# First layer of a four-layer transformer kernel: start-up order, a split maximum, and weight generation on column halves

**Trace summary.** How to read it: one execution, slowest core, us unless ns; L and a number is a source line. 1 busy time by engine, 2 the same in 40 slices (tenths; PEclk the granted TensorE clock), 3 DMA queues, 4 the chain that set the end, 5 groups by cost and what they waited for, 6 DMA issues and landing times. The chain is left out here.

```text
span 907.1 us, 22156 instructions
## 1 busy us (share of the span) xinstructions
PE 832.4 (92%) x9106; PEld 628.5 (69%) x9131; DVE 685.3 (76%) x864; ACT 499.6 (55%) x705; POOL 433.2 (48%) x293
## 2 busy tenths in 40 slices
PE   4789999999999977776899999999999998999996
PEld 3656666666676635665787788878878886777774
DVE  6586786867868896698788888887888866566466
ACT  4544444344535424665876677766867466365451
POOL 6361321313312362477578767777677646441100
PEclk9999999999999998888999999999999999999999
DMA  9414333242433334200000000000000000686781
GB/s 294 132 58 141 94 117 118 94 140 94 118 119 120 114 111 166 88 14 14 2 15 14 13 2 14 14 14 13 2 14 16 13 14 1 156 180 156 183 187 70
DMA packets 59788, 73.47 MB, mean 81 GB/s; under 512 B 20720, under 2 KB 45296, under 8 KB 59120
## 3 DMA queue, kind: packets, MB, share of 16 engines
q1 hardware_dynamic: 59696, 72.15, 29.0%
HBM read 46.57 MB, written 21.36 MB: 75 GB/s over the span
## 5 line engine op out<-in xcount | busy, mean ns | idle before, releaser
L902 ACT ACTIVATE g<-bank 128x512 f32<-128x512 f32 x64 | 38.4, 599 | 139.3 <-PE bank L406 139.2
L404 PE MATMUL bank<-norm_hi,ff_hi 128*128 128x512 f32 x256 | 108.7, 424 | 5.2 <-ACT f_g L1028 3.3
L405 PE MATMUL bank<-norm_lo,ff_hi 128*128 128x512 f32 x256 | 100.3, 392 | 0.0
L406 PE MATMUL bank<-norm_hi,ff_lo 128*128 128x512 f32 x256 | 100.0, 391 | 0.0
L1256 DVE TENSOR_TENSOR h<-bank,g 128x512 f32<-128x512 f32 x64 | 44.2, 691 | 70.4 <-PE bank L406 70.4
L787 POOL TENSOR_TENSOR pT_lo<-pr,pT_hi 128x1024 bf16<-128x1024 f32 x32 | 79.7, 2496 | 28.5 <-ACT pT_hi L1011 28.5
L406 PE MATMUL bank<-norm_hi,k_lo 128*128 128x512 f32 (+1 forms) x256 | 87.4, 341 | 0.0
L1503 DVE TENSOR_TENSOR f_lo<-f_h,f_hi 128x512 fp32r<-128x512 f32 x64 | 71.3, 1114 | 13.7 <-ACT f_hi L1035 13.7
L404 PE MATMUL bank<-norm_hi,k_hi 128*128 128x512 f32 x128 | 62.1, 485 | 4.8 <-DVE up_lo L416 2.4
L1498 DVE TENSOR_TENSOR f_h<-bank,f_g 128x512 f32<-128x512 f32 x64 | 43.8, 684 | 29.8 <-PE bank L406 25.0
L1754 PE MATMUL score<-raw_a,hsd 128*128 128x512 f32 x112 | 60.3, 621 | 5.2 <-ACT raw_b L913 5.2
(11 more groups left out here) (247 smaller groups left out, 2527.1 us busy)
## 6 DMA issues: line engine op xcount, KB each, us to landing
raw_a<-in_genW SPq DMA_DIRECT2D x64, 256.0 KB
generated<-raw_b SPq DMA_DIRECT2D x32, 512.0 KB, 3.1
wd<-generated SPq DMA_DIRECT2D x16, 512.0 KB, 5.8
wu<-generated SPq DMA_DIRECT2D x16, 512.0 KB, 7.1
x<-in_xT SPq DMA_DIRECT2D x8, 512.0 KB, 13.5
vB<-vT SPq DMA_DIRECT2D x64, 64.0 KB, 2.2
out_T<-o SPq DMA_DIRECT2D x16, 256.0 KB, 6.8
raw_a<-in_upT SPq DMA_DIRECT2D x4, 512.0 KB, 7.8
```

The source lines that it names most:

```text
L404: nc.tensor.matmul(out_, w_hi, hi, start=start, stop=False)
L405: nc.tensor.matmul(out_, w_hi, lo, start=False, stop=False)
L406: return nc.tensor.matmul(out_, w_lo, hi, start=False, stop=stop)
L902: nc.scalar.activation(g[:, m % 2], bank[2 * (m % 2)][:], ACT.Gelu).then_inc(g_ready, 1)
```

**Timings so far.**

| what | value |
|---|---|
| time, median of 3 runs | 909.06 us (908.1 to 911.05) |
| profiled execution: own time / span | 908.63 us / 907.1 us |
| TensorE busy, share of span | 832.4 us, 92% |
| VectorE busy | 685.3 us, 76% |
| ScalarE busy | 499.6 us, 55% |
| GpSimd busy | 433.2 us, 48% |
| TensorE busy in tenths, 40 equal slices | 4789999999999977776899999999999998999996 |
| granted TensorE clock, same slices | 9999999999999998888999999999999999999999 |
| DMA traffic | 73.47 MB |

**Computes.**

```python
# layer 0: gated feed-forward with quantized activations and ternary weights
scale = cond @ norm_w.T + 1.0
h = x * (scale[:, None, :] * rsqrt(mean(x * x, -1) + EPS))
val, gate = split(h @ up_w.T, 2, axis=-1)            # 256 -> 2 x 1024
h = val * gelu(gate)
s = 127.0 / clip(max(abs(h), axis=-1), 1e-5)
hq = clip(round(h * s), -128, 127) / s
x = x + hq @ weight_quant(down_w).T
# layer 1: attention and a gated feed-forward, both modulated by cond
# layer 2: per-sequence weights, generated from cond (h_lang)
Wd_b = Wd + ((h_lang @ Wdd.T + bdd) * 0.1).reshape(B, 128, 256)
Wu_b = Wu + ((h_lang @ Wdu.T + bdu) * 0.1).reshape(B, 256, 128)
x = x + relu(x @ Wd_b.T + bd) @ Wu_b.T + bu
# layer 3: layer norm with a conditional shift
```

**Change tried.** The bias terms join the four-byte product: the stationary operand is now 66 rows by 64 columns (condition times 0.1, a row of 0.1, a row of 1), and a step is four products of 256 columns, two on each column half of the array. The base tensors, their arithmetic and their transfers are gone; a generator load is 66 partitions and one column half, and the last chunk uses a third buffer. In the setup, ScalarE reads the first norm before it splits weights, GpSimd makes the low parts of the first four weight tiles, and the second chunk's mean moves behind the setup. The first chunk's maximum is taken in two halves, one inside the first chunk; two steps of the weight rounding move to the second chunk.

```diff
 # setup: SyncE, GpSimd, VectorE
-for h in range(2):
-    for j in range(2):
-        sp.dma_start(cin[h * GSTAGES:(h + 1) * GSTAGES, j], genW[GK - 1 - j, :, h]).then_inc(base_in, 16)
...
+nc.gpsimd.memset(hsd[:, 0:B], 0.1).then_inc(set_pool, 1)
+nc.gpsimd.affine_select(out=hsd[:, 0:B], in_=hsd[:, 0:B], compare_op=ALU.not_equal, fill=1.0,
+                        base=-(COND + 1), pattern=[[0, B]], channel_multiplier=1).then_inc(set_pool, 1)
...
+split_weights(None, None, raw_a[:], up_hi, up_lo, by_tile[0:4], uph_ready, upl_ready, 0, pool)
 norm0.pool_sum(pool, 1)
...
-base_terms(dve, 0)
-base_terms(dve, 1)
-split_weights(None, dve, raw_a[:], up_hi, up_lo, by_tile[0:2], uph_ready, upl_ready)
...
-split_weights(None, dve, raw_a[:], up_hi, up_lo, by_tile[2:4], uph_ready, upl_ready, 2)
 # setup: ScalarE, TensorE
-act.wait_ge(up_in[0], 32)
-split_weights(act, None, raw_a[:], up_hi, up_lo, by_tile[0:2], uph_ready, upl_ready)
 norm0.act_read(act, 0, True)
 norm0.act_root(act, 0)
-split_weights(act, None, raw_a[:], up_hi, up_lo, by_tile[2:4], uph_ready, upl_ready)
+act.wait_ge(up_in[0], 32)
+split_weights(act, None, raw_a[:], up_hi, up_lo, by_tile[0:4], uph_ready, upl_ready)
...
-norm0.act_read(act, 1)      # now behind the first hidden tile
-norm0.act_root(act, 1)
...
-norm0.pe_mean(pe, 1)        # now behind the first hidden tile
 # generator loads
-for h in range(2):
-    sp.dma_start(gin[h * COND:(h + 1) * COND, par], genW[0:COND, s, h]).then_inc(gin_ready[par], 16)
-sp.dma_start(gb[0:6, par], gen_base[:, span(s, GCOLS)]).then_inc(gin_ready[par], 16)
+sp.dma_start(gin[0:GK, half], genW[:, s, :, half * 512:(half + 1) * 512]).then_inc(gin_ready[half], 16)
...
 # layer 0, VectorE: first chunk's maximum, weight rounding
+if "p" in what and "y" not in what and early(c, 2):
+    maximum_rest(0, 0)
...
-if early(c, 1) and m == 0:
-    base_terms(dve, 2)
...
-if early(c, 1) and m == 7:
-    quantize_weights(2)
-    quantize_weights(3)
+if early(c, 1) and m == 3:
+    maximum_part(0, 0)
...
+if "p" in what and "y" not in what and early(c, 2) and m in (2, 3):
+    quantize_weights(m)
 # TensorE: one generation step
-nc.tensor.matmul(to, hsd[:], gin[:, s_par, half], start=True, stop=False)
-nc.tensor.matmul(to, pick[:], gb[:, s_par, half], start=False, stop=True).then_inc(gen_psum, 1)
+for part in range(2):
+    for h_ in range(2):
+        mm = nc.tensor.matmul(to[h_ * B:(h_ + 1) * B, span(part, 256)], hsd[0:GK, 0:B],
+                              source[0:GK, h_, span(part, 256)], start=True, stop=True, tile_position=(0, h_ * B))
+mm.then_inc(gen_psum, 1)
```

More of the change, by code:

```diff
@@ L93, in build @@
         LIN_B, WEIGHT, BIAS, BU, OUT_B, BD = range(6)
-        base3 = nc.dram_tensor("base3", [2, 3, GSTAGES * GCOLS], BF16, kind="Internal").ap()
         hsd = sb(ctx, "hsd", [P, P])
-        pick = sb(ctx, "pick", [P, P], BF16)
         gb = sb(ctx, "gb", [P, 2, GCOLS], BF16)
@@ L101, in build @@
         sel = sb(ctx, "sel", [P, 8, L], BF16)
-        gin = raw_a[:, 2 * GCOLS:4 * GCOLS].rearrange("p (s n) -> p s n", s=2)
+        gin = raw_a[:, 2 * GCOLS:4 * GCOLS].rearrange("p (s h n) -> p s h n", s=2, h=2)
         gout = raw_b[:].rearrange("p (s n) -> p s n", s=2)
@@ L110, in build @@
         cv_dve = sem("cv_dve")
-        c_ready = sem("c_ready")
-        base_in = sem("base_in")
         x_in = [sem("x_in0"), sem("x_in1"), sem("x_in_rest")]
-        base_sent = sem("base_sent")
         gout_sent = [sem("gout_sent0"), sem("gout_sent1")]
@@ L120, in setup @@
             with w:
-                cT = sb(w, "cT", [P, B])
+                cT = sb(w, "cT", [COND, B])
                 cW = place("cW", [COND, 8, D], F32, END_AT)
-                pickf = sb(w, "pickf", [6, P])
                 small_in = sem("small_in")
@@ L144, in _ @@
                         load_up(0)
-                        for dst, src in ((cT[0:COND], condT), (cT[COND:P], condT), (cW[:], condW), (vec[:], vecs), (parity[:], mask)):
+                        for dst, src in ((cT[0:COND], condT), (cW[:], condW), (vec[:], vecs), (parity[:], mask)):
                             sp.dma_start(dst, src).then_inc(small_in, 16)
@@ L155, in _ @@
                         nc.gpsimd.memset(ident[:], 0.0).then_inc(set_pool, 1)
-                        nc.gpsimd.memset(pickf[:], 1.0).then_inc(set_pool, 1)
+                        nc.gpsimd.memset(hsd[:, 0:B], 0.1).then_inc(set_pool, 1)
                         pool.wait_ge(set_pool, 2)
@@ L188, in _ @@
                             nc.vector.memset(tile[:, 1:2], eps / 2).then_inc(set_dve, 1)
-                        nc.vector.memset(hsd[:], 0.0).then_inc(hs_ready, 1)
                         nc.vector.memset(ones[:], 1.0).then_inc(set_dve, 1)
[L191 to L195, removed]
-                        base_terms(dve, 0)
-                        base_terms(dve, 1)
-                        split_weights(None, dve, raw_a[:], up_hi, up_lo, by_tile[0:2], uph_ready, upl_ready)
-                        dve.wait_ge(small_in, 80)
-                        for h in range(2):
-                            at = slice(h * COND, (h + 1) * COND)
-                            nc.vector.tensor_scalar(hsd[at, at], cT[at], 0.1, None, ALU.mult).then_inc(hs_ready, 1)
+                        dve.wait_ge(small_in, 64)
+                        dve.wait_ge(set_pool, 4)
+                        nc.vector.tensor_scalar(hsd[0:COND, 0:B], cT[0:COND], 0.1, None, ALU.mult).then_inc(hs_ready, 1)
                         nc.vector.tensor_tensor(w2[:], vec[:, WEIGHT, :], vec[:, WEIGHT, :], ALU.mult).then_inc(set_dve, 1)
@@ L235, in _ @@
                         norm0.pe_mean(pe, 0, True)
-                        pe.wait_ge(small_in, 80)
+                        pe.wait_ge(small_in, 64)
                         for v in range(8):
@@ L406, in product, with split_weights @@
             return nc.tensor.matmul(out_, w_lo, hi, start=False, stop=stop)
-        def split_weights(act, dve, raw, hi, lo, columns, hi_sem, lo_sem, before=0):
+        def split_weights(act, dve, raw, hi, lo, columns, hi_sem, lo_sem, before=0, pool=None):
             for i, first in enumerate(columns):
@@ L416, in split_weights @@
                     nc.vector.tensor_tensor(lo[to][:, where], raw[:, at], hi[to][:, where].bitcast(F32), ALU.subtract).then_inc(lo_sem, 1)
+                if pool is not None:
+                    pool.wait_ge(hi_sem, before + i + 1)
+                    nc.gpsimd.tensor_tensor(lo[to][:, where], raw[:, at], hi[to][:, where].bitcast(F32), ALU.subtract).then_inc(lo_sem, 1)
         def by_parity(cols):
@@ L466, in build @@
         ys = place("ys", [P, HALVES, T], F32, YS_AT)
-        cin = q[0:2 * GSTAGES].rearrange("p m t -> p (m t)").bitcast(F32).rearrange("p (j n) -> p j n", j=2)
-        cs = ys[0:2 * GSTAGES].rearrange("p h t -> p (h t)")
-        c3 = h[0:2 * GSTAGES, 1, 4:7].rearrange("p m t -> p (m t)").bitcast(BF16).rearrange("p (i n) -> p i n", i=3)
         wsum_ready = sem("l0_wsum")
@@ L474, in build @@
         upl_ready = sem("l0_upl")
[L477 to L487, removed]
         spread_rows = place("spread_rows", [P, 4, P], F32R, DIAG_AT)
@@ L540, in layer0_attention @@
                 y_done = sem("l0_y_done")
-                wround = h[:, 1, 0:4].rearrange("p m t -> p (m t)")
-                gin_ready = [sem("gin_ready0"), sem("gin_ready1")]
+                wround = place("wround", [P, 2048], F32, Q_AT)[:]
+                gin_ready = [sem("gin_ready0"), sem("gin_ready1"), sem("gin_ready2")]
+                gin_more = over(gb, "gin_more", [P, 2, 512], F32)
                 gen_psum = sem("gen_psum")
@@ L672, in _, with load @@
                     def _(sp):
[L674 to L678, removed]
-                        sp.wait_ge(upl_ready, 8)
[L680 to L685, removed]
-                                sp.dma_start(gin[h * COND:(h + 1) * COND, par], genW[0:COND, s, h]).then_inc(gin_ready[par], 16)
-                            sp.dma_start(gb[0:6, par], gen_base[:, span(s, GCOLS)]).then_inc(gin_ready[par], 16)
+                        sp.wait_ge(upl_ready, 8)
+                        def load(s, half):
+                            if not (isinstance(s, int) and s == 0):
+                                sp.wait_ge(gen_psum, s * 2 + half - 1)
+                            sp.dma_start(gin[0:GK, half], genW[:, s, :, half * 512:(half + 1) * 512]).then_inc(gin_ready[half], 16)
                         def send(s, par):
@@ L691, in send, with load_tail @@
                             sp.dma_start(scratch[:, s], gout[:, par]).then_inc(gout_sent[par], 16)
-                        load(0, 0, True)
-                        load(1, 1, True)
+                        load(0, 0)
+                        load(0, 1)
                         sp.dma_start(raw_a[:, 0:2048].rearrange("p (k n) -> p k n", k=2), qkvoT).then_inc(raw_ready, 16)
-                        with sp.Fori(1, GSTAGES // 2, 1) as i:
+                        load(1, 0)
```

(66 more changed lines are left out.)

**After the run.** The kernel needs nearly the same time, 0.49% more.

The changed kernel takes 914.13 us (median of 20 runs, 911.42 to 917.77) against 909.87 us before (20 runs, 907.26 to 914.10). The ratio is 1.0049 with a 95% interval of 1.0035 to 1.0063: it is slower by half a per cent, 4.3 us by the medians and 3 to 6 us by the interval. The profiled execution spans 913.9 us against 907.1 us.

A forecast was written before the change was run, and what follows sets the result against it. The prediction took TensorE as the bound of the first layer from 70 us on. Savings of 1.5 (start), 3.5 (first maximum) and 5.6 us (generation), about 10.5 us, gave 898.5 us, range 888 to 924.

The forecast's parts named there:

- the rival: Generation steps: four-byte products on column halves run one after the other, 1.72 us a step, ending at 940 us; slower given 0.31.
- the mechanism: Generation step: the four products of 256 columns overlap on two column halves, streaming 0.86 us as before.
- the price of the shape: Generation step: changing the array's shape for the column halves was estimated to cost 0.1 us.
- dropping the two-byte product: Generation step: without this product a step falls from 1.07 us, saving 0.1 us a step, 5.6 us over 56 steps.
- The start: Setup: ScalarE reads the first mean product before the weight splits, giving back up to 1.9 us, counted as 1.5.
- The maximum: First chunk's 7.3 us VectorE reduction: half moves into the first chunk, where TensorE's 4.2 us idle shrinks; counted 3.5 us.

**Why the prediction was wrong.**

The main cause is two costs that together outweigh the one part that paid. Each generation step pays about 0.26 us for going to the column halves and back, where the prediction allowed 0.1 us, so a step became longer and not shorter. And the second chunk's mean, moved from the setup into the first chunk, makes the first generated piece 6.75 us late, which the prediction gave no price at all. (A piece is what one of the 64 generation steps makes; the time at which ScalarE starts to copy it out is taken as its time.) The measured 914.1 us lies between the predicted 898.5 us and the 940 us of the rival, but for neither of their reasons.

**Generation: the mechanism held, the price of the shape did not.** The prediction said that products on the two column halves overlap, that a step streams 0.86 us, and that going to the halves and back costs 0.1 us, so that dropping the two-byte product saves 0.1 us a step. The overlap is real: eight records of 0.38 us lie in 1.08 us. But the mis-sized term is the change of shape: the 0.1 us stood on no row, and it measured 0.26. With the step made one product of 512 columns on the whole array, a step held TensorE 0.94 us, and with the same 512 columns on one column half 1.20 us: 0.26 us for the two turns (0.25 us on the average of 54 steps). Dropping the two-byte product did save about what was counted, 0.2 us a step. So a step went from 1.14 to 1.21 us, and 54 steps cost 4.0 us where 5.6 us over 56 steps were to be won. With the step put on the whole array alone, half of its output left out, the kernel took 896.3 us against 914.1 us; of these 18 us, 14.2 fall on the steps. The Trainium skill, "TensorEngine Tiling (Array Packing)", section "Key Properties", says that a change of tiling mode drains TensorE. The trace agrees in that a gap stands at the turn: the first product in the other shape starts 0.32 us after the last one, where products of one shape follow at 0.23 us.

**The start: a read was moved to the front and another into the way.** The prediction counted 1.5 us for reading the first norm ahead of the weight splits. The read did come 2.8 us earlier (9.03 against 11.84 us), but the first product started at 25.27 us where it had started at 25.34 us. The step that failed is the path: that read was not what the setup waited for. In the kernel before, the last work ahead of the setup's barrier was ScalarE's root for the second chunk, and VectorE's norm chain ended 1.4 us earlier:

```profile
15.30 1.58 DVE L304 TENSOR_TENSOR norm_nt<-norm_nt,norm_y 128x512 f32<-128x512 f32 x2
...
22.44 1.22 DVE L396 TENSOR_TENSOR norm_lo<-norm_n,norm_hi 128x1024 fp32r<-128x1024 f32 x1
...
24.41 0.63 ACT L282 ACTIVATE norm_y<-norm_y 128x512 f32<-128x512 f32 x1
```

In the changed kernel that root is gone from the setup, and VectorE's chain ends last, at 24.95 us. It begins when the last small transfer is in, at 12.1 us (13.9 before), and runs slower from there: two multiplications of 128 by 512 took 3.48 us, where they took 1.58 us before, beside two-input subtractions that now run on GpSimd. So the 1.7 us by which the transfer came earlier were lost again. These are two of the chain's rows and a GpSimd row of the changed kernel:

```profile
13.03 3.48 DVE L278 TENSOR_TENSOR norm_nt<-norm_nt,norm_y 128x512 f32<-128x512 f32 x2
...
14.24 1.71 POOL L393 TENSOR_TENSOR up_lo<-raw_a,up_hi 128x512 fp32r<-128x512 f32 x1
...
23.72 1.23 DVE L370 TENSOR_TENSOR norm_lo<-norm_n,norm_hi 128x1024 fp32r<-128x1024 f32 x1 [1.12 <-ACT norm_hi L361]
```

The Trainium skill, "GPSIMD Engine Reference", section "Key points", says that GpSimd shares its SBUF interfaces with VectorE and that it contends with VectorE instructions that have two SBUF inputs. The trace agrees where GpSimd's instruction has two inputs too (1.74 us for each VectorE multiplication); beside GpSimd's one-input selects in the kernel before they took 0.79 us. No run took the split off GpSimd, so this part is read from the trace and not shown by a run.

**The step that was missed altogether.** The prediction gave no price to moving the second chunk's mean, read and root out of the setup. They landed between the first and the second GELU, where ScalarE has to change its table for the root and back (1.28 us each) and first waits for the mean product; GpSimd's part of that norm, and the VectorE work queued behind it, are late with them. The second GELU started at 36.3 us instead of 31.7, and the first generated piece came 6.75 us late. With that move alone undone the first product came 0.9 us later, the first piece 6.4 us earlier, and the kernel took 910.7 us, level with the kernel before (ratio 0.9998, 0.9978 to 1.0019).

**The maximum: right, and too small.** The prediction counted 3.5 us for halving the 7.3 us reduction that TensorE waited for. The first half runs in the first chunk, where VectorE was busy for only 4.84 of 10 us before (40 to 50 us), and the stretch from the first to the second generated piece fell from 10.2 to 4.4 us, 5.7 us. With the whole maximum and the rounding put back the kernel took 921.9 us, 7.8 us more; no run separates the two.

**The other side.** The strongest way to the other side was named as products on the halves that run one after the other, 940 us. They do not; the slower end came from the edges of each step and from the start, which was not named.

The sum by the generated pieces of the profiled executions before and after: 6.75 us lost in the first chunk, 5.7 won at the turn to the second, 4.0 lost over the steps and 1.7 in one fall of the clock, 1.9 won in the last eight pieces, 4.9 us late at the last. What the last eight won is not settled: the third buffer was not tried alone. Nor is it known in how many runs the clock falls at a chunk's turn: between 90 and 310 us it did so in two of the six profiled executions of the kernels and their variants. From the first SiLU of the second layer (5.3 us late) to the last one (5.3 us late) nothing changes; the last 32 us, from that SiLU on, add another 1.5 us. There TensorE had the lower clock from 900 to 904 us (mean 0.57), where the kernel before kept the full one in the matching stretch (1.00 from 893 to 897 us). All three profiled executions with such a fall took 32.3 us for this stretch and the three without it 30.6 to 30.8, so the 1.5 us go with the clock and not with the steps; whether the change makes the fall more frequent is open.

**What to carry to other kernels.**

Narrow products that overlap on parts of the array are not free inside a stream of full-width ones: count the two turns for every visit (0.26 us here), group visits, or pay more columns and stay in one shape. When an activation is moved, look at which table its new neighbours use and which engines wait for its result, not only at whether its engine has room. Before a read is moved to the front, look for what the stage waits for last. Split a long reduction so that one part runs where its engine has room: that was worth 5.7 us here, while the first product after the reordered setup came no earlier.

**What the runs showed of the hardware.**

- Four-byte products on two column halves overlap well: eight records of 256 columns took 1.08 us, two of 512 on one half 1.07 us, two of 512 on the whole array 1.02 to 1.10 us.
- A stretch of idle time can cost twice: TensorE came back from the 4.3 us wait in the first chunk at the lower of its two clock levels (mean granted clock 0.67 from 40 to 50 us), and from the 2.4 us wait of the run with the mean back in the setup at full clock (1.00 over the same stretch).
- Going from the whole array to a column half and back for one step cost 0.25 us on the average of 54 steps: 251.78 us from piece 2 to piece 56 on one column half, 238.45 us on the whole array, with the same 512 columns.
- VectorE's two-input operations took 1.74 us each beside GpSimd's two-input ones, and 0.79 us beside GpSimd's one-input selects before.
